# A slot table sorted by engine, so that each register load reads eight words in a row

## The diff under test

The slot table is laid out by engine.

The table keeps its four words per slot. Before, a slot's four words stand together. After, each eight slots have 32 words of which the first 16 are TensorE's (two per slot), then 8 are ScalarE's and 8 SyncE's. Store and load of the table become three transfers each, and every register load takes eight neighbouring words.

```diff
-        steps = pl[0:1, 5, NP_ - 4 * BPAD:NP_].bitcast(i32).rearrange("p (s c) -> p s c", c=4)
+        steps = pl[0:1, 5, NP_ - 4 * BPAD:NP_].bitcast(i32)
+        steps_by = steps.rearrange("p (g x) -> p g x", x=4 * BODY)
...
-        def steps_at(engine, slot, n, first, last, top):
+        def steps_at(engine, at, n, top):
             return nc.values_load_multi_w_load_instructions(
-                steps[0:1, slot:slot + n, first:last + 1], engines=[engine], min_val=0, max_val=top,
+                steps[0:1, at:at + n], engines=[engine], min_val=0, max_val=top,
...
-            sp.dma_start(plan_d[:].rearrange("(j q c) -> q j c", q=P, c=4), plan_i[:, :, :], allow_slow_non_contiguous=True).then_inc(st_plan, 16)
-            sp.wait_ge(st_plan, 16)
+            for at, n, cut in ((0, 2, slice(0, 2)), (2 * BPAD, 1, slice(2, 3)), (3 * BPAD, 1, slice(3, 4))):
+                sp.dma_start(plan_d[at:at + n * BPAD].rearrange("(j q c) -> q j c", q=P, c=n), plan_i[:, :, cut],
+                             allow_slow_non_contiguous=True).then_inc(st_plan, 16)
+            sp.wait_ge(st_plan, 48)
             await_unit(sp, "t_keys", 4)
-            sp.dma_start(steps, plan_d[:].rearrange("(o s c) -> o s c", o=1, c=4)).then_inc(ld_row, 16)
+            for at, n, to in ((0, 2, 0), (2 * BPAD, 1, 2), (3 * BPAD, 1, 3)):
+                sp.dma_start(steps_by[:, :, to * BODY:(to + n) * BODY],
+                             plan_d[at:at + n * BPAD].rearrange("(o g x) -> o g x", o=1, x=n * BODY)).then_inc(ld_row, 16)
...
-                    rows = steps_at(mybir.EngineType.SP, s, BODY, 3, 3, A_ROWS - 1)
+                    rows = steps_at(mybir.EngineType.SP, 4 * s + 3 * BODY, BODY, A_ROWS - 1)
...
-                        banks = steps_at(mybir.EngineType.Activation, s, BODY, 2, 2, (BANKS - 1) * 512)
+                        banks = steps_at(mybir.EngineType.Activation, 4 * s + 2 * BODY, BODY, (BANKS - 1) * 512)
...
-                        banks = steps_at(mybir.EngineType.PE, s, BODY // 2, 0, 1, (BANKS - 1) * 512)
+                        banks = steps_at(mybir.EngineType.PE, s // BODY * 4 * BODY + s % BODY * 2, BODY, (BANKS - 1) * 512)
```

More of the change, by code:

```diff
@@ L529, in load_block @@
                 sp.dma_start(a_blk[n % ABLK][:, 0:VB_COLS[u]].rearrange("p (g r) k -> p g (r k)", r=STRIP), A_d[:, u * SPB:u * SPB + k, :]).then_inc(a_in[n % ABLK], 16)
-            sp.wait_ge(ld_row, 16)
-            sp.wait_ge(st_plan, 32)
+            sp.wait_ge(ld_row, 48)
+            sp.wait_ge(st_plan, 64)
             loaded = 0
@@ L1374, in _ @@
             act.wait_ge(q_low, CHUNKS)
-            act.wait_ge(ld_row, 16)
+            act.wait_ge(ld_row, 48)
             def top_of(n):
@@ L1706, in _ @@
             pe.matmul(ps[:, BANKS - 1, 0:KEYS], no_weights, key_row, start=True, stop=True).then_inc(counted, BANKS)
-            pe.wait_ge(ld_row, 16)
+            pe.wait_ge(ld_row, 48)
             def block_products(n, first, end):
```

## The program it belongs to

```python
h = jnp.maximum(_layernorm(x, axis=-1), 0.0)
x = x + _L0_gnn_ref(h, edge_index, ...)     # the others likewise: _L1_ (mixed messages), _L2_ (segment_max), _L3_ (gated)

def _L0_gnn_ref(x, edge_index, W_pre, b_pre, W_conv, b_conv, W_upd, b_upd):
    h = x @ W_pre + b_pre
    src = edge_index[0]
    dst = edge_index[1]
    loop_mask = (src != dst).astype(h.dtype)[:, None]
    for l in range(L):                       # L = 3
        msgs = h[src] * loop_mask
        agg = jax.ops.segment_sum(msgs, dst, num_segments=N)
        x_neigh = agg @ W_conv[l] + b_conv[l]
        h = jnp.concatenate([x_neigh, h], axis=-1) @ W_upd[l] + b_upd[l]
        h = jax.nn.relu(h)
    return h
```

## Baseline

| | |
|---|---|
| median of 3 runs | 5933.3 us (5930.97 to 5949.02) |
| profiled execution | 5935.11 us, span 5933.3 us |
| TensorE matmul, busy | 5070.9 us (85%) |
| VectorE, busy | 3647.4 us (61%) |
| ScalarE, busy | 2723.9 us (46%) |
| granted TensorE clock, mean | 0.926 |
| 108 to 600 us: TensorE busy, clock | 311.81 of 492 us, 0.61 |
| 600 to 1432 us: TensorE busy, clock | 791.98 of 832 us, 0.99 |

### Its profile

How to read it: one execution, slowest core, us unless ns; L and a number is a source line. 1 busy time by engine, 2 the same in 40 slices (tenths; PEclk the granted TensorE clock), 3 DMA queues, 4 the chain that set the end, 5 groups by cost and what they waited for, 6 DMA issues and landing times.

```text
span 5933.3 us, 104692 instructions
## 1 busy us (share of the span) xinstructions
PE 5070.9 (85%) x27719; PEld 3601.0 (61%) x27720; DVE 3647.4 (61%) x9506; ACT 2723.9 (46%) x7037; POOL 1836.9 (31%) x1948
## 2 busy tenths in 40 slices
PE   4666999999999999788888888778888888899998
PEld 3322677777888888444444444556665556677775
DVE  6665777775443343566666666745555555678886
ACT  4444444443111111666666666622222222478885
POOL 0000000000110000466666666466666666221111
PEclk8666999999999999888889898799999999999999
DMA  2222555555554554111111111223333333233331
GB/s 84 88 89 92 187 180 192 182 188 175 202 200 176 204 192 164 54 44 45 45 45 45 44 45 45 66 82 87 87 86 86 86 87 86 69 120 129 130 134 38
DMA packets 385990, 650.09 MB, mean 110 GB/s; under 512 B 88548, under 2 KB 327102, under 8 KB 360587
## 3 DMA queue, kind: packets, MB, share of 16 engines
q1 hardware_dynamic: 328252, 526.22, 26.6%
q0 software_dynamic: 57424, 120.01, 7.5%
HBM read 511.57 MB, written 134.42 MB: 109 GB/s over the span
## 4 chain that ended last, share of the span: by engine, by line
PE 57%; another core or an unknown queue 17%; issue 9%; ACT 7%; DVE 6%; DVEq 1%; DMA 1%; ACTq 1%; SPq 0%; POOL 0%; POOLq 0%
PE ps L1717 19%; PE ps L1838 11%; PE ps L1752 10%; PE ps L1976 7%; ACT ps L1521 2%; ACT planes L1526 2%; PE ps L1837 2%; PE ps L1639 2%; PE ps L1621 1%; DVE planes L1136 1%; ACT scaled L1474 1%; DVE tabs L1300 1%; PE ps L1748 1%; DMA A_d<-scaled 1%
## 5 line engine op out<-in xcount | busy, mean ns | idle before, releaser
L1717 PE MATMUL ps<-planes 128*128 128x384 bf16 (+1 forms) x7350 | 1250.3, 327 | 2.8 <-issue 1.4
L603 POOL DMA_INDIRECT rg<-tab_L,tabs x832 | 803.9, 966 | 1081.3 <-DMA tab_L<-planes 587.6
L1717 PEld LDWEIGHTS ps<-planes 128*128 128x128 f16 (+1 forms) x7350 | 1038.4, 142 | 159.7 <-issue 9.2
L1474 ACT ACTIVATE scaled<-onehot,rg 128x128 f32<-128x128 f32 x2912 | 892.7, 388 | 410.2 <-PE ps L1838 182.3
L1838 PE MATMUL ps<-scaled,rg 128*128 128x512 f32 x1664 | 1033.6, 714 | 0.0
L1418 ACT ACTIVATE scaled<-ps 128x392 f16 x1184 | 558.6, 496 | 730.8 <-PE ps L1752 446.9
L1036 DVE TENSOR_SCALAR rg<-onehot,tabs 128x392 f16<-128x392 f16 x2368 | 637.6, 321 | 414.2 <-PE ps L1752 380.0
L1837 PEld LDWEIGHTS ps<-rg,onehot 128*128 128x128 f32 x1664 | 344.7, 216 | 756.0 <-issue 429.7
L1752 PE MATMUL ps<-rg 128*128 128x392 f16 x2368 | 657.6, 401 | 22.6 <-DVE rg L1036 1.9
L1976 PE MATMUL ps<-tabs,planes 128*128 128x256 f32 x2450 | 587.8, 392 | 12.6 <-DVE tabs L1300 10.4
L833 DVE TENSOR_TENSOR planes<-planes,ps 128x128 f32 x832 | 238.9, 287 | 570.2 <-remote 480.1
(11 more groups left out here) (273 smaller groups left out, 6804.3 us busy)
## 6 DMA issues: line engine op xcount, KB each, us to landing
planes<-A_d SPq DMA_DIRECT2D x196, 1568.0 KB, 8.3
A_d<-scaled SPq DMA_DIRECT2D x1184, 98.0 KB, 1.7
planes<-rows_d SPq DMA_DIRECT2D x209, 256.0 KB
rg<-tab_L,tabs POOLq DMA_INDIRECT x1248
planes<-tab_L,tabs POOLq DMA_INDIRECT x416
real_row<-real_d SPq DMA_DIRECT2D x200, 32.0 KB, 4.2
planes<-w_d SPq DMA_DIRECT2D x209, 9.0 KB
tab_L<-planes SPq DMA_DIRECT2D x7, 476.0 KB, 3.1
```

The lines of the kernel that those rows point to most:

```text
L603: pool.indirect_dma_start(ring[:, q * GROUP + g, 0:width], None, table[:, :], bass.IndirectOffsetOnAxis(idxT[:, at:at + 1], 0)).then_inc(g ...
L1474: last = act.activation(scaled[:, s % 4, m * P:(m + 1) * P], onehot[:, q % 2, g, :], ACT.Copy, scale=ring[:, s, D + m:D + m + 1])
L1717: last = pe.matmul(ps_agg(u), a_blk[n % ABLK][:, 0:w, k], q_rows[n // VB % 2][:, k].rearrange("p t n -> p (t n)"), start=(k == 0), stop=(k ...
```

## On the chip

Change in run time: -4.1%.

The kernel takes 5692.6 us (median of 8 runs, 5683.16 to 5702.62) against 5933.5 us (median of 8 runs too; the first three gave 5933.3 us), ratio 0.9588 with a 95% interval of 0.9575 to 0.9602: 241 us less, and 22 us below the low end of the range. The profiled execution took 5697.37 us with a span of 5695.6 us, 237.7 us less than the span before.

What follows compares the result with a forecast made beforehand. The prediction took TensorE's load of eight words to bound the build without products. Taking 132 us there and 20 us between the products off the time before gave 5780 us, range 5715 to 5850 us.

Steps and rivals of the forecast that it cites:

- this load bounds the part without products: Up to about 600 us, where slots are built without products: TensorE's load of eight words bounds the stretch, 4.62 us per group.
- eight words in a row cost 0.4 to 0.7 us: TensorE's register load: eight neighbouring words should cost some 0.4 to 0.7 us, against a median of 2330 ns.
- TensorE's idle time per group of four slots: Build without products: idle time of 1.69 us per group, nearly all ahead of the first matmul after the load, shrinks below 0.5 us.
- the number of loads stays: Register loads: the change leaves their count as it is.
- the longer set-up: Ahead of the first slot: three stores and three loads of the table in place of one each, counted as nothing.
- The rival: Register loads: words in a row are still fetched one by one, loads stay near 2 us, time 5935 us; chance 0.07.
- The step that failed: Build without products: a group takes 3.4 us, within 3.2 to 3.7 us, with TensorE's work at its present speed.
- the term of 110 x 1.2 = 132 us: Build without products: 110 groups of four slots each get 1.2 us shorter, 132 us in all.
- a higher clock: Build without products: if the clock rises, VectorE's 2.85 us and what lies between set the group; its range starts at 3.2 us.
- The 2.85 us: Build without products: VectorE's busy time per group, (227.7 + 71.9) / 105, it otherwise waits for TensorE.
- The second term: Between the products: TensorE idles only 19.1 us ahead of the slot's first matmul in 800 us; 20 us counted as gain.

## Looking back

### Why the prediction was right in kind and too small

**The main cause.** The kernel went from 5933.5 to 5692.6 us because TensorE's register load of eight words, every four slots, takes 597 ns in place of 2330 ns, since the words are read in a row. Matmuls that are already queued run on during the load: before, in the part of the build without products, matmuls start up to 0.57 us into a load and none later until it ends. They don't cover it: of the 176 us that TensorE was idle from 115 to 600 us, 154 us lie within its register loads. With TensorE's load alone reading the same eight words in another order, the kernel took 5877.1 us, 0.9988 of the time before: nearly the whole gain went, and the first product started at 611.1 us (412.5 us with the change, 619.2 us without), though the other two engines kept their short loads.

**What was right.** That this load bounds the part without products, that eight words in a row cost 0.4 to 0.7 us (597 ns measured), that TensorE's idle time per group of four slots shrinks from 1.69 us to below 0.5 us (0.45 us measured), that the number of loads stays, and that the longer set-up costs next to nothing: TensorE's first register load starts at 107.5 us against 106.5 us before. The rival, that words in a row are still fetched one by one at about 2 us a load, fell by the 597 ns. The Trainium skill, "Runtime: NRT & Kernel Launch", section on instruction fetch mechanics, gives about 200 ns per register even in bulk. The same page of the Trainium skill, in its table of terms, has that instruction as a load of registers from HBM; the table of this kernel lies on the core, in SBUF, and no run here loads from HBM, so the trace doesn't contradict the figure. Here words in a row took 597 / 8 = 75 ns each, and words apart 2256 / 8 = 282 ns.

**The step that failed: TensorE's matmuls of a group were priced at their old speed.** The forecast was 5780 us, from 110 groups without products that take 3.4 us in place of 4.62 us (132 us), and 20 us later on. A group measured 2.66 us. The idle time fell as forecast, by 1.24 us; but TensorE's busy time fell as well, from 2.94 to 2.21 us, and the 1.2 us that the forecast took off a group had nothing for this. The speed before was a result of the pauses: with 1.69 us of idle time in every group TensorE was granted a clock of 0.61, with 0.45 us it was granted 0.98, and the mean of a matmul that counts edges went from 480 to 356 ns. That it is the clock and not the load shows in the kernel before with twelve added matmuls after every fourth slot: at a clock of 1.00 and with the load still at 2262 ns the same matmul took 352 ns. So the term of 110 x 1.2 = 132 us should have been 110 x (4.62 - 2.66) = 216 us, of which some 80 us (110 x 0.73) are the faster matmuls; the first product starts 206.7 us earlier.

The prediction did allow for a higher clock, but only down to 3.2 us, by VectorE's 2.85 us and some more. That limit was too high too. The 2.85 us add up the times of two groups of instructions, which overlap; by the window VectorE was busy 290.69 / 105 = 2.77 us per group before, and is busy 274.64 / 107 = 2.57 us after, in which a one-hot row takes as long as before (317 and 318 ns) but VectorE no longer pauses between them.

**What the clock is worth by itself.** In the kernel before, the twelve added matmuls after every fourth slot brought the clock to 1.00 with the load as long as ever; the time fell to 0.9961, from 5885.5 to 5860.7 us, and the first product started at 585.9 us. So the higher clock gave about 25 us there, with added matmuls that fill TensorE. Its full worth with a long load stays open, and so does what the short load would give at the old clock.

**The second term, 20 us between the products, was 37 us.** I had read TensorE's idle time ahead of the slot's first matmul, 19.1 us in 800 us, as all that could be won. That was the wrong measure: TensorE's whole idle time in this part was 33 us before and 40 us after, and what fell is its busy time, from 778.70 to 735.98 us for the same work. The part from the first product to the last slot went from 812.4 to 775.4 us, and was 812.5 us again with TensorE's load alone put back, so all of the gain needs that load short; with ScalarE's put back it was 777.1 us and with SyncE's 771.8 us, so neither of these by itself takes the gain away. With both put back it was 796.2 us, in an execution of 5799.2 us where the median is 5783.5 us; a second trace of the change itself had 784.3 us, so the 37 us are known to about 10 us. The profile models the end of a matmul, and how a long load makes TensorE's busy time longer there is not shown. After the change TensorE is still busy 95% of this part. The stores of the strips to DRAM went from 6.1 to 27.9% of its chain of waits, though ScalarE's own wait for them did not grow (99.9 us before, 87.6 us after), so that they are the next limit is likely but not shown.

**The other two engines' loads are conditions, not causes.** With only ScalarE's load put back the ratio was 0.9740, with only SyncE's 0.9674, with both 0.9726, against 0.9588 for the whole change. The first product starts at 495.6, 460.9 and 495.7 us: once TensorE's load is short, the next engine with a long load sets the pace, and in the part without products the slowest one alone decides. TensorE waits for it, and its clock from 150 to 400 us falls too, from 0.98 to 0.74, 0.90 and 0.76.

### What to carry to other kernels

Lay out a table that engines load into registers in the order in which each engine reads it: here the same eight words cost TensorE 0.6 us in a row and 2.3 us apart, and where no other work was queued ahead, most of that was idle time. When a pause of TensorE is taken away, price its matmuls at the clock that it may then be granted, not at that of the rows with the pause: here a matmul of 480 ns became one of 356 ns. Take an engine's busy time from a window and not as the sum of its groups, which overlap, and check that busy and idle time together give the length of the stretch. Then shorten the load on every engine of the loop, since the one left out becomes the pace.

### What the hardware showed that was not expected

- The order alone makes the difference: the same eight words of the same addresses took 597 ns in a row and 2256 ns in the order 0, 2, 4, 6, 1, 3, 5, 7 on TensorE, 668 and 2160 ns on ScalarE, 528 and 1779 ns on SyncE.
- Pairs of neighbours inside a load were not cheaper: TensorE's load before, four pairs, took 2330 ns.
- On TensorE four words in a row (of another table, in a later layer) took 334 ns and eight 597 ns, so by estimate (597 - 334) / 4 = 66 ns for each further word.
- The length of a matmul that counts edges went with the granted clock: 480 ns at 0.61 and 356 ns at 0.98 (before and after), 352 ns at 1.00 with added matmuls and the long load, 449 ns at 0.74 with ScalarE's load put back (150 to 400 us).
